# Layer 1 in the first convolution's idle bank, split one tile earlier, three spreads in 32-row tiles

### What does this kernel compute?

```python
# x: (16, 32, 256, 256) float32; _gn: group norm, 16 groups of 2 channels
def layer0(x, gw1, gb1, gw2, gb2, sw, sb, k1, kb1, k2, kb2):
    g = mean(x, axis=(2, 3))
    glog = relu(g @ gw1.T + gb1) @ gw2.T + gb2
    slog = einsum('bchw,nc->bnhw', x, sw) + sb
    w = softmax(glog[:, :, None, None] + slog, axis=1)   # 4 weights a pixel
    w = w * top2_mask(w); w = w / sum(w)                 # the two largest
    return (x * w[0] + conv3x3(x, k1, kb1, dil=1) * w[1]
            + conv3x3(x, k2, kb2, dil=2) * w[2] + avgpool3x3(x) * w[3])

x = x + layer0(_gn(x), ...)
x = x + conv3x3(_gn(x), weight, bias)                    # layer 1
```

### What does the change do?

Layer 1's split (ScalarE and GpSimd) is done for tile t of unit s - 16 in step s at tile t, where it was done one tile later; in a sample's first step both tiles are done at t = 1. Layer 1's matmuls write the bank of the first convolution that the current tile doesn't use, and stand ahead of the pooled ones; VectorE's residual follows in the same tile. The freed bank gives each of the three spreads a bank of its own. A spread has now 2 matmuls, with 32 rows of weights by 128 columns, in three row groups, and all three are issued ahead of the first convolution. TensorE's loop body has four samples in place of one.

```diff
--- before.py
+++ after.py
+TURN = 4
...
-        sel = [sb(f"sel{m}", [P, QU, P], F16) for m in range(1, N_OPS)]
+        sel = sb("sel", [P, QU, P], F16)
...
-        p_l1 = pb("p_l1", [P, QT, W])
-        p_w = [pb(f"p_w{j}", [P, QT, W]) for j in range(2)]
+        p_w = [None] + [pb(f"p_w{m}", [P, QT, W]) for m in range(1, N_OPS)]
...
-        def spread_bank(t, m):
-
-            return (3 * t + m - 1) % 2
+        def l1_bank(j):
+
+            return p_v1[(j + 1) % 2]
...
+        def split1_tiles(s, t):
+
+            if not has(s - LAG + SPLIT1):
+                return ()
+            if out0_event(s) is None:
+                return (t,)
+            return ((), range(TU))[t]
...
-                    nc.vector.scalar_tensor_tensor(dst, p_l1[:], 1.0 / (X_SCALE * W_SCALE), dst, ALU.mult,
+                    nc.vector.scalar_tensor_tensor(dst, l1_bank(j)[:], 1.0 / (X_SCALE * W_SCALE), dst, ALU.mult,
...
-                order = (("residual", "router", "router", "sum", "router", "router", "sum", "early", "product",
-                          "product", "router", "product", "router", "late", "x"),
-                         ("residual", "router", "router", "sum", "router", "router", "sum", "router", "product",
-                          "mid1", "router", "router", "product", "late1", "product", "x"))
+                order = (("router", "router", "sum", "router", "router", "sum", "early", "product", "product", "router",
+                          "residual", "product", "router", "late", "x"),
+                         ("router", "router", "sum", "router", "router", "sum", "router", "product", "mid1",
+                          "router", "router", "product", "late1", "residual", "product", "x"))
...
-                    streams = dict(sum=sum_stages(k - 1), residual=residual(k - LAG * TU - 1),
+                    streams = dict(sum=sum_stages(k - 1), residual=residual(k - LAG * TU),
...
-            def split1(k):
-                g, t = divmod(k - 1 - (LAG - SPLIT1) * TU, TU)
-                if has(g):
-                    split_tile(1, g, t)
+            def split1(s, t):
+                for tile in split1_tiles(s, t):
+                    split_tile(1, s - LAG + SPLIT1, tile)
...
-                    g1, t1 = divmod(s * TU + t - 1 - (LAG - SPLIT1) * TU, TU)
-                    if has(g1):
-                        low_part(1, g1, t1)
+                    for tile in split1_tiles(s, t):
+                        low_part(1, s - LAG + SPLIT1, tile)
...
-            def spread(n, u, t, ops):
-
-                k = n * NT + u * TU + t
-                need(pe, rw_ready, 3 * k + ops[-1] - 2)
-                for m in ops:
-                    for g in range(QT):
-                        for b in range(B4):
-                            last = mm(p_w[spread_bank(t, m)][b * C:b * C + C, g, :],
-                                      sel[m - 1][:, t * QT + g, b * C:b * C + C], w_row[:], start=True, stop=True)
-                    last.then_inc(pw_ready, 1)
+            def spread(n, u, t):
+
+                need(pe, rw_ready, 3 * (n * NT + u * TU + t))
+                for g in range(QT):
+                    for m in range(1, N_OPS):
+                        rows = slice(m * K_OP, (m + 1) * K_OP)
+                        last = mm(p_w[m][:, g, :], sel[rows, t * QT + g, :], w_row[rows, :], start=True, stop=True)
+                        if g == QT - 1:
+                            last.then_inc(pw_ready, 1)
...
-                        spread(n, u, t, (1, 2))
+                        spread(n, u, t)
                         if t == 0:
                             pe.wait_ge(seams_in[0][u % 2], seams_count(n, u))
                         need(pe, out0_ready, k - 1)
+                        need(pe, out_ready, k - LAG * TU)
                         vertical(p_v1[t], w_v1, 0, u, t).then_inc(v1_psum, 1)
...
-                        spread(n, u, t, (3,))
...
+                    if runs1:
+                        v = (u - LAG) % NU
+                        if t == 0:
+                            pe.wait_ge(seams_in[1][v % 2], seams_count(n + (u - LAG) // NU, v))
+                        need(pe, out_ready, k - LAG * TU - 1)
+                        if live or k <= G * TU:
+                            need(pe, out0_ready, k)
+                        vertical(l1_bank(t), w_l1, 1, v, t).then_inc(l1_psum, 1)
                     if runs0:
                         need(pe, pool_weighted, k)
                         pooled(u, t).then_inc(pool_psum, 1)
                     if t == 0 and out0_end:
                         group_mean(1, n - 1)
-                    if runs1:
-                        v = (u - LAG) % NU
-                        if t == 0:
-                            pe.wait_ge(seams_in[1][v % 2], seams_count(n + (u - LAG) // NU, v))
-                        need(pe, out_ready, k - LAG * TU)
-                        vertical(p_l1, w_l1, 1, v, t).then_inc(l1_psum, 1)
...
-            with pe.Fori(2, NS - 1) as n:
-                for u in range(NU):
-                    step(n, u)
-            for s in range(G - NU, LAST_STEP + 1):
+            with pe.Fori(0, (NS - 3) // TURN) as i:
+                for r in range(TURN):
+                    for u in range(NU):
+                        step(i * TURN + (2 + r), u)
+            for s in range((2 + (NS - 3) // TURN * TURN) * NU, LAST_STEP + 1):
                 step(*place(s))
```

More of the change, by code:

```diff
@@ L199, in build @@
                   (stage_sw, [w_sw[:, p_, :] for p_ in (HI, LO)])]
-        N_TAPS = 3 * len(vertical_taps()) + B4 + N_OPS - 1
-        small = [(avg_sb[:], avg), (idn[:], ident),
+        N_TAPS = 3 * len(vertical_taps()) + B4
+        small = [(avg_sb[:], avg), (idn[:], ident), (sel[:].rearrange("p q m -> p (q m)"), select),
                  (w_pool[:, 0, :], vpool), (gb1_sb[:], gb1), (gw2_sb[:], gw2t), (gb2_sb[:], gb2), (sb_sb[:], sb_),
@@ L296, in _ @@
                 sp.dma_start(dst, src).then_inc(consts_in, 16)
[L298 to L301, removed]
+            sp.wait_ge(stage_zero, 1)
             for k, b, kh in vertical_taps():
@@ L400, in _ @@
             nc.vector.memset(flat[:, 0:starts[-1]], 0.0).then_inc(stage_zero, 1)
-            for m in range(1, N_OPS):
-                nc.vector.memset(sel[m - 1][:], 0.0).then_inc(stage_zero, 1)
             init = Order(dve, init_step, 0, 30)
@@ L749, in op_weights @@
                 need(act, READERS[m], k)
-                nc.scalar.activation(rw[m][:], p_w[spread_bank(k % TU, m)][:], ACT.Copy,
+                nc.scalar.activation(rw[m][:], p_w[m][:], ACT.Copy,
                                      scale=UNSCALE[m]).then_inc(rw_ready, 1)
@@ L774, in step @@
                             weights_row(s + 1)
-                    split1(k)
+                    split1(s, t)
             stats_root(0, 0)
```

### What does the profiler show before the change?

One profiled execution on the slowest core, in us unless ns is written; L12 is line 12 of the kernel. 1 busy time (PEld: TensorE's weight loads), 2 busy tenths in 40 slices (PEclk: granted clock), 3 DMA queues, 4 the chain that ended last, 5 costly groups with the idle time before them and its releaser, 6 DMA issues.

```text
span 4914.7 us, 206107 instructions
## 1 busy us (share of the span) xinstructions
PE 4410.3 (90%) x86720; PEld 2369.1 (48%) x86720; DVE 3921.4 (80%) x8955; ACT 2881.1 (59%) x4719; POOL 2398.4 (49%) x2052
## 2 busy tenths in 40 slices
PE   4889999899998999989998999999999899999986
PEld 2544455444454445444444444544445445455542
DVE  7998888778887887878877878788888788788762
ACT  3566566556565565656655666556556566556654
POOL 2555455444544445445444444444445455455542
PEclk9999999999999999999999999999999999999999
DMA  6668888788887878878887778887878878877765
GB/s 187 162 151 225 214 214 218 207 216 226 212 214 204 213 211 223 224 201 211 214 226 209 205 211 214 215 224 206 210 212 214 223 208 220 214 205 196 199 170 165
DMA packets 350719, 1018.85 MB, mean 207 GB/s; under 512 B 74608, under 2 KB 93264, under 8 KB 349776
## 3 DMA queue, kind: packets, MB, share of 16 engines
q1 hardware_dynamic: 349776, 1005.30, 77.7%
HBM read 257.38 MB, written 134.22 MB: 80 GB/s over the span
## 4 chain that ended last, share of the span: by engine, by line
PE 27%; DMA 21%; issue 14%; DVE 13%; POOL 13%; ACT 6%; SPq 4%; ACTq 0%; POOLq 0%; DVEq 0%
DMA seams<-norm 21%; PE p_l L890 11%; PE p_v L890 9%; POOL norm L792 6%; POOL base L802 5%; PE p_w L881 3%; ACT norm L712 3%; POOL base L799 2%; PE p_dil L900 2%; SPq L325 2%; DVE image L581 1%; DVE bst L398 1%; ACT scaled L702 1%; PE p_pool L910 1%; DVE p_v L608 1%
## 5 line engine op out<-in xcount | busy, mean ns | idle before, releaser
L792 POOL TENSOR_TENSOR norm<-scaled,norm 128x512 f16<-128x512 f32 x1024 | 1119.4, 1093 | 2281.2 <-ACT norm L712 2272.4
L750 ACT ACTIVATE rw<-p_w 128x512 f32<-128x512 f32 x1536 | 865.8, 595 | 1844.6 <-PE p_w L881 1823.7
L890 PE MATMUL p_l<-norm,w_l 128*32 128x512 f16 x9216 | 1126.3, 389 | 332.0 <-DMA seams<-norm 309.6
L890 PE MATMUL p_l<-seams,w_l 128*32 128x512 f16 x9216 | 1127.3, 389 | 0.0
L890 PE MATMUL p_v<-seams,w_v 128*32 128x512 f16 x9216 | 1115.0, 385 | 0.0
L890 PE MATMUL p_v<-norm,w_v 128*32 128x512 f16 x9216 | 1113.2, 385 | 0.0
L900 PE MATMUL p_dil<-dil_wins,w_v 128*32 128x512 f16 x18432 | 1088.3, 378 | 0.0
L702 ACT ACTIVATE scaled<-image,coef 128x512 f32<-128x512 f32 x1024 | 829.2, 810 | 98.7 <-POOL norm L792 49.8
L890 PEld LDWEIGHTS p_l<-norm,w_l 128*32 128x32 f16 x9216 | 453.5, 96 | 835.9 <-issue 385.7
L712 ACT ACTIVATE norm<-image,coef 128x512 f16<-128x512 f32 x1024 | 824.7, 805 | 5.0 <-DMA seams<-norm 5.0
L597 DVE SCALAR_TENSOR_TENSOR image<-p_l,image 128x512 f32<-128x512 f32 x512 | 352.1, 688 | 579.1 <-PE p_l L890 579.1
(11 more groups left out here) (90 smaller groups left out, 5441.9 us busy)
## 6 DMA issues: line engine op xcount, KB each, us to landing
seams<-norm SPq DMA_DIRECT2D x832, 325.0 KB, 4.9
dil_wins<-norm SPq DMA_DIRECT2D x1856, 130.0 KB, 3.5
image<-in_x SPq DMA_DIRECT2D x256, 512.0 KB, 5.5
out_y<-image SPq DMA_DIRECT2D x256, 512.0 KB, 4.2
xs<-in_x SPq DMA_DIRECT2D x468, 256.0 KB, 5.3
seams<-norm SPq DMA_DIRECT2D x192, 260.0 KB, 4.3
dil_wins<-norm SPq DMA_DIRECT2D x192, 97.5 KB, 2.9
seams<-norm SPq DMA_DIRECT2D x192, 65.0 KB, 4.5
```

Source lines behind the costliest of these rows:

```text
L750: nc.scalar.activation(rw[m][:], p_w[spread_bank(k % TU, m)][:], ACT.Copy, scale=UNSCALE[m]).then_inc(rw_ready, 1)
L792: nc.gpsimd.tensor_tensor(dst[:, :, LO, :], scaled[layer][:], dst[:, :, HI, :], ALU.subtract).then_inc(lo_ready[layer], 1)
L890: last = mm(dst[b * C:b * C + C, :, :], weights[:, kw, wp, tap * C:tap * C + C], rows, start=m == 0, stop=m == len(todo) - 1)
```

### How fast was the old version?

| | us |
|---|---|
| median of 3 runs (lowest to highest) | 4943.86 (4939.79 to 4947.43) |
| the profiled execution's own time | 4916.51 |
| its span | 4914.7 |
| TensorE busy in the span | 4410.3 (90%) |
| VectorE busy | 3921.4 (80%) |
| ScalarE busy | 2881.1 (59%) |
| GpSimd busy | 2398.4 (49%) |
| hardware DMA queue, share of 16 engines' span | 77.7% |

### What was predicted before the run?

TensorE was taken to set the pace, busy 16.75 of 17.86 us a step. From 4944 us, 310, 225 and 45 came off (4364) and 75 went back: 4440 us, 8 times in 10 between 4345 and 4620.

### Faster or slower?

The kernel now needs 5.6% less time.

| | median us | ratio to the kernel before (95% interval) |
|---|---|---|
| before, beside it | 4945.65 | 1 |
| the changed kernel | 4666.72 (4661.66 to 4675.49, 4 runs) | 0.9439 (0.942 to 0.9459) |

What follows compares the result with a forecast made beforehand.

Steps and rivals of the forecast that it cites:

- the spreads' term: TensorE's spread matmuls: from 0.66 us per tile to 0.22 us, side by side, saving 0.44 us x 512 tiles = 225 us.
- The wait for layer 1's seams, 310 us, goes: TensorE's wait for layer 1's seam rows: the copy, asked for some 8 us sooner, removes all 309.6 us.
- The loop gives back 45 us: TensorE's loop closes 3 times instead of 12; about 45 of 68 us idle before transposes and logits goes.
- VectorE has 14.4 us of work in a step of 15.8 us, and 0.3 us a step covers it: VectorE's work comes close to the new step; 0.3 us per step, 75 us in all, was added back.
- Transfers busy 15.2 us a step come close to a bound: Transfers, busy 0.85 of 17.86 us, come close to the new step; they share the 75 us added back.
- The strongest way to the other side: Spreads don't run side by side and in-order VectorE delays TensorE 0.75 us per tile, 384 us: 4973 us; slower given 0.04.

### Why was the prediction wrong?

The gain of 279 us is that of layer 1's earlier split: alone it brought the kernel to 4658 us. The main cause of what is missing: VectorE became the bound, since its small instructions with two SBUF inputs wait for GpSimd's long ones. With GpSimd's instructions cut to an eighth of their elements (the rest left out) and all else as changed, the kernel took 4433 us in one run, in place of 4667, and VectorE was busy 3380 us in place of 4373. That 4433 lies so near the forecast of 4440 is partly luck and does not bear out its sum: the spreads' term was some 80 us too big, and the same shortening also takes 67 us off the kernel with the early split alone, 4658 to 4591 us.

- *The wait for layer 1's seams, 310 us, goes.* Right in the main. It fell to 68 us, and with the early split alone to 16 us. That one edit gave 4658 us, the whole measured gain of the change.
- *The spreads give back 225 us.* The mechanism held, the size was too big, and it was hidden. Three spreads do run side by side, but six matmuls occupy TensorE for 0.33 us a tile and not 0.22, where 24 narrow ones take 0.66. Where spreads follow the pooled matmuls, another 0.11 us goes ahead of them: the first starts 0.32 us after the last pair of the pooled ones, where pairs follow each other by 0.21 to 0.22 us. So a tile gains 0.33 us or 0.22 us, some 145 us over 512 tiles, and with the old spreads put back TensorE's busy time grew by 138 us. My term left out what it costs to change between the two ways of tiling. The Trainium skill's "TensorEngine Tiling (Array Packing)", section "Key Properties", has it so: "Changing tiling mode (not just tile) drains the TensorE". The trace agrees, with about 0.11 us for a change of tiling. With the old spreads put back the changed kernel took 4686 us: of the 138 us, 20 showed (32 by the ratios), as VectorE set the step at 16.96 us either way.
- *The loop gives back 45 us.* Right in kind and too low. With a loop body of one sample the changed kernel took 4729 us, 62 us more (79 us by the ratios of the two): TensorE's long stalls stand at 12 places with the short body and at 2 with the long one, and VectorE waits for the logits behind each.
- *VectorE has 14.4 us of work in a step of 15.8 us, and 0.3 us a step covers it.* This step failed. 14.4 us was no fixed amount of work: it held instructions already stretched by GpSimd (two 128-element ones of the kernel before, its L538 and L542, took 0.75 us in the median, 0.28 us at least), and it depends on which ones meet. Above the least time of each line, the router's stretched lines held about 470 us in the kernel before and about 1,030 us in the changed one. After the change VectorE was busy 16.83 of 17.00 us. The residual and the sum, which free the bank that layer 1 now shares with the first convolution, then come late, and TensorE waits 135 and 27 us for them; those waits are the symptom.
- *Transfers busy 15.2 us a step come close to a bound.* Not the cause of the miss: with short GpSimd instructions the same bytes went through with 0.91 of the time busy over 3,000 us. There the queue and the seam copies do make up 27% of the chain, so they are what comes next.
- *The strongest way to the other side: no gain from the spreads, and 0.75 us of waiting in each tile, 384 us.* Its second half had the right shape (an in-order VectorE that makes TensorE wait for the shared bank), at 162 us in place of 384, but did not name what makes VectorE late. Its first half did not occur: the spreads run side by side.

Taken together: the early split brought 4933 to 4658 us. Bank, orders and faster spreads together, without the longer loop body, took it up again by 71 us (4729 against 4658; 74 us by the ratios), and the loop body gave back 62 us. That reversal shows in the steady step, 16.58 us with the split alone and 16.96 us after the whole change. Which of the bank, VectorE's new order and the spreads' new place set the unlucky meeting was not run one by one and stays open; the spreads' width did not, as the old width left the step at 16.97 us. With GpSimd's instructions short the same parts gain: 4433 us with the whole change against 4591 us with the early split alone. That the meeting is what counts was run: layer 1's low half ahead of the adds in one tile of two, with no work removed, brought the changed kernel from 4667 to 4585 us.

### What carries over to other kernels?

Before giving a fast engine's idle time away, ask what its busy time is made of: take the least time of each instruction from the trace, not the mean. Where VectorE instructions with two SBUF inputs end just behind GpSimd's, shift one list against the other, or let the small ones read an operand from PSUM (the latter was not tried here). And run the parts of a compound change one by one: here one part was the whole gain, and the others cancelled.

### What did the runs show of the hardware?

- A VectorE instruction of 32 elements, 0.17 us at best, took 1.07 us beside a 1.10 us GpSimd instruction; instructions with one input in SBUF and the other in PSUM, and bn_stats, kept their mean time to about 0.01 us in every run. A cast from float32 to float16, with a single input, was also caught: 0.25 us in the mean in the changed kernel, 0.66 us where GpSimd's order put it beside an instruction. The same section of the Trainium skill's "SBUF — State Buffer" names `cast` among the instructions that can take the shared ports in a two-port mode, which this agrees with.
- Thirteen passes through TensorE's loop body (one sample each) in place of three of four samples cost 62 us, some 6 us for each of the ten further ones, and 70 us more of stalls (90 against 20) show on TensorE ahead of the transposes and logits.
- Three row groups of 32 by 128 run side by side: six matmuls of 256 columns, each 0.27 to 0.28 us long, start in two rounds 0.12 us apart, the three of a round within 0.01 us, and the next convolution starts 0.33 us after the first of them.
